# Reordering the vector, GpSimd and residual work inside the steps of a recurrent layer stack

### What does this kernel compute?

```python
for l in range(L):                                   # L = 4
    h = layernorm(x, ln1_w[l], ln1_b[l]); hh = time_shift(h)
    xk = h * tmk[l] + hh * (1 - tmk[l])              # xv, xr likewise
    k, v = xk @ Wk[l].T, xv @ Wv[l].T
    sr = sigmoid(xr @ Wr[l].T)
    x = x + (sr * wkv(time_decay[l], time_first[l], k, v)) @ Wo[l].T
    h = layernorm(x, ln2_w[l], ln2_b[l]); hh = time_shift(h)
    xk = h * cmk[l] + hh * (1 - cmk[l])              # xr likewise, by cmr
    kv = square(relu(xk @ Wck[l].T)) @ Wcv[l].T
    x = x + sigmoid(xr @ Wcr[l].T) * kv
# wkv: per channel, over time: a running maximum pp of k with decay w,
#   aa = e1b * aa + e2b * v ; bb = e1b * bb + e2b     (the numerators and denominators)
#   out = (e1 * aa + e2 * v) / (e1 * bb + e2)
```

### What was edited?

Four places change in the queues. On VectorE the mix for r (`mix1(s, 2)`) goes from the end of step s to the next step, behind the three arguments of the exponentials; the first channel mix (`mix2(s - 2, 0)`) goes ahead of the scan of the denominators (`scan_bb`); and the pad of the first shift's column goes from the first norm to a place behind that mix, for layers 1 to 3. On GpSimd `add_ffn` is done in the step of its product instead of the next one, at the end of the queue's step, and waits for the output's residual sum on VectorE (`x_mid`). No instruction of arithmetic is added or dropped.

```diff
             for s in range(ITEMS):                       # gpsimd
-                do(add_ffn, s - 4)
                 do(shift2, s - 2)
                 do(state_den, s - 1)
                 do(state_num, s - 1)
+                if s >= 3:
+                    pool.wait_ge(S["x_mid"], s)
+                do(add_ffn, s - 3)
 
             A, Z = ITEMS - 2, ITEMS - 1
-            add_ffn(A - 2)
...
             def norm1(n):                                # vector
                 l = n // NG
-                if n % NG == 0:
+                if n == 0:
                     pad(h1, l, LNB, "pad1_set")
...
                 do(own_over_past, s - 1)
+                if s > 2:
+                    do(mix1, s - 1, 2)
+                if s > 2 and (s - 1) % NG == NG - 1:
+                    dve.wait_ge(S["mixed1"], 3 * s)
+                    pad(h1, s // NG, LNB, "pad1_set")
...
                 do(weigh_value, s - 1)
...
-                do(scan_bb, s - 1)
                 if s == 2:
+                    do(scan_bb, s - 1)
                     last_hidden(13)
                 do(mix2, s - 2, 0)
+                if s > 2:
+                    do(scan_bb, s - 1)
...
                 do(running_max, s)
                 do(key_minus_past, s)
-                do(mix1, s, 2)
...
             own_over_past(Z)
+            mix1(Z, 2)
             norm2(A)
```

### What did one profiled run look like?

How to read it: one execution, slowest core, us unless ns; L and a number is a source line. 1 busy time by engine, 2 the same in 40 slices (tenths; PEclk the granted TensorE clock), 3 DMA queues, 4 the chain that set the end, 5 groups by cost and what they waited for, 6 DMA issues and landing times.

```text
span 965.2 us, 11330 instructions
## 1 busy us (share of the span) xinstructions
PE 927.0 (96%) x3178; PEld 486.2 (50%) x3178; DVE 642.8 (67%) x1287; ACT 450.9 (47%) x746; POOL 102.2 (11%) x87
## 2 busy tenths in 40 slices
PE   7999999999999999998999999999999999999998
PEld 2566656666566656665444443433433433334443
DVE  3566566556655666664544486799899999755665
ACT  3433243330533333331111136688788888974221
POOL 0000000000000000000000001233242333501000
PEclk9999999999999999999999999899999999999999
DMA  9200000000000002200545330000000000042333
GB/s 354 103 1 1 1 1 4 1 1 1 0 3 0 0 0 47 44 1 1 131 137 149 111 86 0 1 1 1 0 1 0 1 0 1 1 89 51 81 83 95
DMA packets 17504, 38.19 MB, mean 40 GB/s; under 512 B 2416, under 2 KB 2672, under 8 KB 16944
## 3 DMA queue, kind: packets, MB, share of 16 engines
q1 hardware_dynamic: 17456, 37.61, 13.9%
HBM read 36.16 MB, written 1.44 MB: 39 GB/s over the span
## 4 chain that ended last, share of the span: by engine, by line
PE 77%; DVE 10%; ACT 7%; issue 5%; DMA 0%; POOL 0%; DVEq 0%; SPq 0%; ACTq 0%; POOLq 0%
PE bank L384 11%; PE bank L392 6%; PE bank L502 5%; PE bank L509 5%; PE bank L376 5%; PE bank L772 3%; PE bank L754 3%; PE bank L424 3%; PE bank L407 3%; PE bank L406 3%; PE bank L760 3%; PE bank L394 3%; PE bank L404 3%; PE bank L638 3%; PE bank L365 2%
## 5 line engine op out<-in xcount | busy, mean ns | idle before, releaser
L940 ACT ACTIVATE feat<-bank 128x512 f32<-128x512 f32 x128 | 75.7, 596 | 178.6 <-PE bank L384 178.4
L384 PE MATMUL bank<-stack,wfeat 128*128 128x512 f32 x256 | 127.5, 603 | 0.7 <-DVE stack L1468 0.7
L1474 DVE TENSOR_TENSOR scores<-bank,consts 128x384 f32<-128x384 f32 x128 | 71.1, 555 | 55.8 <-PE bank L394 53.3
L392 PE MATMUL bank<-feat 128*128 128x256 f32 x256 | 83.8, 409 | 4.7 <-DVE scores L1474 4.7
L931 ACT ACTIVATE stack<-bank 64x512 f32<-64x512 f32 x64 | 37.8, 590 | 87.8 <-PE bank L376 87.7
L1563 DVE SCALAR_TENSOR_TENSOR hh<-bank,gb 128x512 f32<-128x512 f32 x64 | 44.1, 690 | 45.3 <-PE bank L502 44.4
L638 PE MATMUL bank<-wk,wrwkv 128*128 128x512 f32 x128 | 64.1, 623 | 5.5 <-DVE wk L1738 4.1
L392 PEld LDWEIGHTS bank<-feat 128*128 128x128 f32 x256 | 40.4, 189 | 57.4 <-issue 36.8
L502 PE MATMUL bank<-nrm,wmoe 128*128 128x512 f32 (+1 forms) x128 | 65.5, 598 | 0.0
L509 PE MATMUL bank<-hh,wmoe 128*128 128x512 f32 x128 | 64.5, 594 | 0.6 <-DVE hh L1563 0.6
L1480 DVE TENSOR_SCALAR den<-bank 128x4 f32<-128x4 f32 x64 | 10.3, 162 | 81.8 <-PE bank L407 81.8
(11 more groups left out here) (185 smaller groups left out, 1740.3 us busy)
## 6 DMA issues: line engine op xcount, KB each, us to landing
gb<-gates SPq DMA_DIRECT2D x96, 256.0 KB, 4.1
wrwkv<-in_wrwkv_dram SPq DMA_DIRECT2D x1, 3328.0 KB, 19.2
wgu<-in_wgu_dram SPq DMA_DIRECT2D x1, 1088.0 KB, 21.0
x<-in_x_dram SPq DMA_DIRECT2D x4, 256.0 KB, 4.6
wmoe<-in_keys_dram SPq DMA_DIRECT2D x1, 1024.0 KB, 9.8
wmoe<-in_vals_dram SPq DMA_DIRECT2D x1, 1024.0 KB, 11.7
out_dram<-x SPq DMA_DIRECT2D x4, 256.0 KB, 6.1
wdn<-in_wdn_dram SPq DMA_DIRECT2D x1, 576.0 KB, 21.8
```

Source lines behind the costliest of these rows:

```text
L384: pe.matmul(bank[FEAT[f % 2]][:, :], wfeat[:, h, :], stack[:, s, h, :], start=True, stop=True).then_inc(S["feat_done"], 1)
L392: pe.matmul(bank[SC][:, 0:T], fk[:, b * T:b * T + P], fq[:, b * T:(b + 1) * T], start=True, stop=True)
L940: act.activation(feat[:, p % 2, (f // 2) % 2, f % 2, :], bank[FEAT[f % 2]][:, :], ACT.Exp).then_inc(S["feat_exp"], 1)
L1474: dve.tensor_tensor(scores[:, i, :], bank[SC][:, 0:3 * P], causal, ALU.mult).then_inc(S["masked"], 1)
```

### How long did it take before?

| | |
|---|---|
| median of 3 runs | 966.87 us (965.99 to 968.82) |
| the profiled execution, its span | 967.02 us, 965.2 us |
| PE, DVE, ACT, POOL busy over the span | 927.0, 642.8, 450.9, 102.2 us |
| the same from 700 to 750 us, in the recurrence | 47.44, 46.88, 42.73, 17.00 us |

### What happened to the run time?

Faster: a run takes 0.78% less time than it did.

The kernel after takes 959.43 us (958.72 to 961.17, 4 runs) against 966.57 us (965.99 to 968.82, 4 runs): a ratio of 0.9922, 95% interval 0.9908 to 0.9937. The profiled execution took 959.76 us with a span of 958.0 us.

A forecast was written before the change was run, and what follows sets the result against it. The prediction took VectorE, busy 46.88 of 50 us, to set the pace in the steady recurrence. About 0.5 us a step over 13 steps gave 6.5 us, so 966.87 - 6.5 = 960.4 us, range 956.5 to 965.0.

The forecast's parts named there:

- VectorE as the pace: Steady part of the recurrence: VectorE sets the pace, busy 46.88 of 50 us, lacking only short waits through ScalarE and TensorE.
- The channel mix: Ahead of the denominators' scan: starts about 1.1 us sooner, L638's products about 0.5, cutting L1713's 0.54 us wait by some 0.3.
- the prediction's two ways to be slower: L1308 stretches the scan, or the denominators' sum, about 0.7 us later, delays the reciprocal: 0.3 us a step, 970.8; chance 0.06.
- The residual sum: Behind the output, beside the running maximum: slows nothing, L1713 returns from 1.14 to about 0.68 us, 0.2 to 0.45 a step.
- The pads: L1614, 0.698 us on average: three of six move to where the norm waited anyway; at most 2 us, half already hidden.
- R's mix: Stays between the residual sum on VectorE and the second norm, whose 0.35 us wait therefore remains.
- The count of steps: Output, second norm's chain and period move forward by about 0.5 us in each of 13 steps, 6.5 us.

### Why was the prediction right, and where its steps were not?

The prediction was 960.4 us, in a range of 956.5 to 965.0; measured were 959.43 us, a gain of 7.1 where 6.5 was forecast. The main cause is that GpSimd's residual sum no longer stands just ahead of the quotient's last product on VectorE: moved alone it brought the kernel from 966.95 to 963.81 us, and with it alone put back the rest of the change took 967.88 us, slower than before (966.43 us in that set of runs). The earlier channel mix takes another 0.33 us off each plain step, but only once that is done.

- **What held the quotient.** VectorE's instructions with two operands in SBUF and GpSimd's sums do not run side by side here: the one that comes second lasts until the first ends and then does its own work. Before, the residual sum ended at 723.72 us and the quotient's product 0.55 us later, having lasted 1.14 us; with the channel mix alone moved it began without a wait, lasted 1.75 us and ended 0.54 us behind the sum. Between 600 and 840 us of the eight traces 237 such instructions begin while a GpSimd sum runs, and each ends 0.54 to 0.56 us behind it. It holds the other way round too: the residual sum itself lasted 1.72 instead of 1.27 us before, because it began beside the shift's difference on VectorE, and ended 1.14 us behind that. With the residual sum beside the running maximum, which reads PSUM, both keep their own time (1.27 and 1.26 us) and the quotient takes 0.68. The Trainium skill says so in "SBUF — State Buffer", section "Who interferes with whom": a VectorE instruction with two SBUF inputs contends with a GpSimd instruction that reads SBUF, and the port pair that the two share is an exclusive lock. This trace agrees, by the 0.54 and 0.55 us.

- **VectorE as the pace: half right.** The prediction took VectorE, busy 46.88 of 50 us, for what sets the pace. Part of that time was waiting: 0.46 of the quotient's 1.14 us. After, VectorE is busy 47.98 of 50 us, and yet the chain that ends last runs on TensorE alone for 9.1 of the step's 16.04 us.

- **The channel mix: the step that failed.** The prediction had the earlier mix move ScalarE's reciprocal forward and cut the quotient's 0.54 us wait by 0.3 us, as a gain that stands by itself and adds to that of the residual sum. Alone it made the kernel slower: 969.36 us against 966.95, the step 16.99 us instead of 16.71. The wait for ScalarE was no bound, since the quotient had to wait for GpSimd's sum anyway. And the denominators' sum, now later, stretches the second channel mix from 0.92 to 1.22 us. The later denominators' sum was one of the prediction's two ways to be slower, at 0.3 us a step; the size came true, by another route than the late reciprocal it named.

- **The residual sum: mechanism half right, size inside.** It was priced at 0.2 to 0.45 us a step, as a product that is slowed. Alone it gave 0.34 us (step 16.37 us, kernel 963.81 us against 966.95). The quotient still waits 0.54 us for the reciprocal there, but that costs nothing: the output's product follows the down products (L649, the second products of the channel part) on TensorE without a gap.

- **The two together.** The plain step falls from 16.71 to 16.04 us, 0.67 us, where the parts measured alone add up to 0.34 - 0.28 = 0.06. With the residual sum alone moved, TensorE's chain begins with the first products of the channel part (L638), which wait for the channel mix; the second four of them start 5.84 us after the second norm. With the mix moved too they start after 5.51 us, and these 0.33 us are what the step loses from 16.37 to 16.04. So the mix brings the forecast 0.3 us, but over TensorE's chain and not over the quotient's wait. Cut in three, the step of before and of after compare so: second norm to scan of numerators 5.21 to 5.50 us, that scan's start to the quotient's end 5.16 to 4.08, quotient's end to the next second norm 6.34 to 6.46.

- **The pads: sized too low.** The prediction gave them at most 2 us with half of it hidden already. In the old order their move is worth 0.16 us in each of three steps (16.87 to 16.71). With the residual sum and the channel mix moved, the pad, two columns that last 1.23 us because they wait for the numerators' sum, holds three steps at 16.77 us instead of 16.04: 3 x 0.73 = 2.2 us. In the times, moving the pads on top of these two brought 962.06 to 959.26 us, in different sets of runs (ratios to before 0.9947 and 0.9929).

- **R's mix: right in the steady steps.** It was said to change nothing, since it stays ahead of the same second norm. Put back alone in the whole change it gave 959.26 us, with the same steps of 16.04 us. The prediction left out the first step, from the second norm of the first group to that of the second, where the move saves 0.65 us in the traces (25.16 to 24.50 us).

- **The count of steps, and luck.** The forecast took 13 steps of 0.5 us. In the trace ten steps gained 7.1 us in all (0.64 to 0.83 each, with a pad 0.82 to 0.83). The steps with the 14 narrow products for a layer's biases gained nothing: 17.59 us before and 17.60 after where the clock stayed at full. Fewer steps, more in each: two errors that offset each other, so that the sum came so near is in part luck.

### What carries over to other kernels?

An instruction that lasts longer than its own kind does elsewhere can hide a wait, and the profile counts it as busy: compare its end with the end of what the other engine ran beside it before pricing a wait ahead of it. Where VectorE and GpSimd both work from SBUF, place GpSimd's sums beside VectorE's work on PSUM, and count every small SBUF instruction in between as one that may last as long as its neighbour. When two delays end near the same instruction, a part of a change tried alone can be worth less than nothing and still be needed for the whole.

### What did the runs show of the hardware that was not expected?

The wait behind GpSimd has nothing to do with the size of the instruction that waits: the pad of 128x2 elements lasts 1.23 us beside a sum and 0.16 us away from one. Nor does it take two operands in SBUF: the pad reads one, and the 12 pads that began beside a sum in the eight traces all ended 0.02 to 0.03 us behind it.

It is not GpSimd being busy that holds VectorE, either. Late in the kernel after, GpSimd raises 128x16 elements to a power and is shown busy for 2.91 us from 821.58; VectorE's sum of two SBUF operands that starts beside it at 822.35 keeps its 0.68 us.

The granted clock of TensorE sometimes halves after the 14 narrow products of the biases (128x1 each), though TensorE counts as busy through them. After, at the last of the three such places in the steady steps (columns as in the first fence):

```profile
744.00:745.00 1.00, 1.00 (x12) 1.00 (x10) 1.00 (x2) 0.84 (x2) 0.00 (x0) 1.00 0.00 0
745.00:746.00 1.00, 1.00 (x7) 0.72 (x7) 1.00 (x3) 0.00 (x0) 0.53 (x1) 0.84 0.00 0
746.00:747.00 1.00, 1.00 (x2) 0.34 (x1) 1.00 (x1) 0.00 (x0) 0.56 (x1) 0.50 0.00 0
747.00:748.00 1.00, 1.00 (x3) 0.41 (x2) 1.00 (x4) 0.68 (x2) 0.00 (x0) 0.50 0.00 0
```

0.50 is the level of 1.2 GHz. In the eight traces the clock fell at 8 of the 24 such places: at the first in six traces, at the second in none, at the third in two. At the first place TensorE had stood idle for 1.5 to 2.1 us, about one microsecond ahead of the narrow products. The step at the last place took 18.97 us after, and 17.60 us at the same place in the kernel with r's mix put back. At the first such place it happened before and after, for steps of 20.62 and 18.96 us, and with r's mix and the pads alone moved that step took 17.61, at full clock. So the profiled execution of before lost 1.66 us more at the first place and that of after 1.4 us more at the last, which about cancels. Why it comes in one execution and place and not in another was not tried.
